# Recommender with ragged histories: shorter user of two in the first group, float32 one-hots in one pass, fused rank lookup, and another order in the last two chunks

**Profile.** How to read it: one execution, slowest core, us unless ns; L and a number is a source line. 1 busy time by engine, 2 the same in 40 slices (tenths; PEclk the granted TensorE clock), 3 DMA queues, 4 the chain that set the end, 5 groups by cost and what they waited for, 6 DMA issues and landing times.

```text
span 1055.8 us, 17052 instructions
## 1 busy us (share of the span) xinstructions
PE 753.4 (71%) x3417; PEld 422.5 (40%) x3418; DVE 674.5 (64%) x2067; ACT 406.2 (38%) x913; POOL 764.7 (72%) x810
## 2 busy tenths in 40 slices
PE   4367787868787887776676877677777674777665
PEld 2144343535343544443343434334344342434433
DVE  7767667676767676657475676757667474664543
ACT  6323544444443433333333444333434243333333
POOL 5756677777777777777777777777777777777770
PEclk9668997989797868888886898888889798877887
DMA  4116211111111111111111111111111111111121
GB/s 147 26 20 22 26 27 27 26 27 26 27 27 27 27 27 27 27 27 26 27 27 26 27 27 27 27 27 27 27 27 27 26 27 27 27 26 27 27 25 3
DMA packets 42615, 30.37 MB, mean 29 GB/s; under 512 B 28704, under 2 KB 28848, under 8 KB 42608
## 3 DMA queue, kind: packets, MB, share of 16 engines
q0 software_dynamic: 25728, 26.40, 15.5%
q1 hardware_dynamic: 16880, 3.90, 1.7%
HBM read 29.79 MB, written 0.01 MB: 28 GB/s over the span
## 4 chain that ended last, share of the span: by engine, by line
POOL 36%; issue 19%; PE 4%; POOLq 3%; DMA 1%; ACT 1%; DVE 1%; ACTq 0%; DVEq 0%; SPq 0%
POOL hist_in L439 36%; POOLq L454 2%; DMA hist_in<-in_table,idx 1%; PE psL L677 1%; PE psL L682 1%; PE psT L665 1%; PE psL L755 1%; ACT hist_pe L510 0%; POOLq L459 0%; PE psS L784 0%; POOLq L452 0%; ACT rows_x L516 0%; PE psX L672 0%; POOLq L456 0%; DMA idx<-rows_all 0%
## 5 line engine op out<-in xcount | busy, mean ns | idle before, releaser
L439 POOL DMA_INDIRECT hist_in<-in_table,idx x804 | 763.4, 950 | 263.9 <-issue 242.0
L677 PE MATMUL psL<-itemT,aw 128*128 (+1 forms) x216 | 150.8, 789 | 9.6 <-ACT itemT L521 9.6
L665 PE MATMUL psT<-cst,hist_pe 128*128 128x128 f32 x432 | 82.6, 322 | 88.9 <-ACT hist_pe L510 88.7
L978 DVE TENSOR_TENSOR pT<-psT,itemT 128x512 f32<-128x512 f32 x108 | 74.7, 692 | 109.2 <-ACT hT L571 78.7
L682 PE MATMUL psL<-hT,aw 128*128 128x512 f32 x216 | 142.9, 749 | 0.0
L992 DVE TENSOR_REDUCE rows_x<-prod 128x585 f32 (+1 forms) x108 | 129.5, 1199 | 17.0 <-DVE prod L987 14.7
L755 PE MATMUL psL<-pT,aw 128*128 128x512 f32 x214 | 129.1, 689 | 7.8 <-DVE pT L978 5.5
L763 PE MATMUL psL<-h,aw 128*64 128x256 f32 x428 | 74.5, 429 | 75.7 <-ACT h L556 75.5
L556 ACT ACTIVATE h<-psL,aw 128x512 f32<-128x512 f32 x107 | 73.5, 687 | 140.8 <-PE psL L755 140.3
L987 DVE TENSOR_TENSOR prod<-rows_x,psS 128x585 f32<-128x585 f32 x108 | 82.8, 766 | 65.7 <-ACT psS L549 36.7
L549 ACT ACTIVATE psS<-score,neg_max 128x9 f32<-128x9 f32 x107 | 29.1, 272 | 201.8 <-DVE neg_max L1109 201.8
(11 more groups left out here) (210 smaller groups left out, 1042.7 us busy)
## 6 DMA issues: line engine op xcount, KB each, us to landing
hist_in<-in_table,idx POOLq DMA_INDIRECT x804, 2.4
idx<-rows_all SPq DMA_DIRECT2D x108, 4.0 KB
hist_nat<-in_history SPq DMA_DIRECT2D x3, 500.0 KB, 6.0
mw<-in_mlp SPq DMA_DIRECT2D x1, 658.5 KB, 7.4
aw<-in_attention SPq DMA_DIRECT2D x1, 420.5 KB, 7.4
cst<-in_consts SPq DMA_DIRECT2D x1, 348.5 KB, 3.1
side_nat<-in_side SPq DMA_DIRECT2D x1, 272.0 KB, 6.7
first<-in_first SPq DMA_DIRECT2D x1, 132.0 KB, 2.3
```

The costliest lines, as they stand in the source:

```text
L439: pool.indirect_dma_start(out=hist_in[:, p, j, :], out_offset=None, in_=a["table"], in_offset=bass.IndirectOffsetOnAxis(ap=idx[p][:, j:j + ...
L665: ins = pe.transpose(psT[:, q * P:(q + 1) * P], hist_pe[:, q * P:(q + 1) * P], ident)
L677: pe.matmul(psL1[:, :].rearrange("p (q n) -> p q n", q=PAIRS), w_item, item, start=True, stop=False)
L978: dve.tensor_tensor(pT[:, :].rearrange("p (q n) -> p q n", q=PAIRS), psT[:, :].rearrange("p (q n) -> p q n", q=PAIRS), item, ALU.mult).the ...
```

**Old kernel.**

- time, median of 3: 1057.76 us (1055.51 to 1059.99)
- the profiled execution: 1057.73 us, span 1055.8 us
- busy: GpSimd (POOL): 764.7 us, 72%
- busy: TensorE (PE): 753.4 us, 71%
- busy: VectorE (DVE): 674.5 us, 64%
- busy: ScalarE (ACT): 406.2 us, 38%
- mean granted TensorE clock: 0.841
- indirect gathers issued on POOL: 804, of 950 ns each
- chunks of compute: 107

**Computes.**

```python
u_emb, i_emb = user_W[user_id], item_W[item_id]
c_emb, d_emb = cat_W[item_category], dur_W[item_dur_bkt]
hist = hist_W[history_seq]                              # 2048 x 200 x 64
tb = broadcast(i_emb)
feat = concatenate([hist, tb, hist * tb, hist - tb])
h = relu(relu(feat @ aW0 + ab0) @ aW1 + ab1)
scores = where(history_seq == 0, -1e9, h @ aW2 + ab2)
pooled = einsum('bl,bld->bd', softmax(scores), hist)
x = concatenate([u_emb, i_emb, c_emb, d_emb, user_dense, item_dense, pooled])
return sigmoid(relu(relu(x @ mW0 + mb0) @ mW1 + mb1) @ mW2 + mb2)
```

**Patch.**

- Group 0 takes from each partition the shorter of its first two users instead of the first; both histories now come with the first load, VectorE counts their rows and blends by a 0/1 factor (`swap`), the ids and the dense side data are swapped likewise, and the longer one takes the place of the second user.
- `pick` and `hot` (one-hots) are float32; the histories, side data and the category table are no longer split into bf16 parts: one float32 matmul where there were three (permute), and one in `look_up`.
- The rank lookup (multiply 128 x 3045, then reduce) becomes 15 fused operations of 203 columns with an accumulated output.
- TensorE's wait for `pick` in chunk 0 moves from ahead of the second layer to `permute`.
- In the last two chunks of a group the second layer and scores come ahead of the work for the next chunk; in the very last group the work for a next chunk is left out, and the pooling of the group is finished before the next one's item is extracted.

```diff
-        v1 = sb("v1", [P, G1, VW], BF16)
-        v2 = sb("v2", [P, G1, VW], BF16)
-        v3 = sb("v3", [P, G1, SW], BF16)
+        moving = sb("moving", [P, G1, VW])
-        pick = sb("pick", [P, G1, P], BF16)
+        pick = sb("pick", [P, G1, P])
-        hot = sb("hot", [P, NV + 1, P], BF16)
+        hot = sb("hot", [P, NV + 1, P])
...
-            chain(dve.tensor_scalar(z_0[:, :], hist_0, float(LAST), -float(NH), ALU.min, ALU.max))
+            chain(dve.tensor_scalar(z_two[:, :, :].rearrange("p k l -> p (k l)"), hist_two, float(LAST), -float(NH),
+                                    ALU.min, ALU.max))
+            dve.tensor_scalar(is_row[:, :, :], z_two[:, :, :], float(LAST), None, ALU.is_lt).then_inc(swap_step, 1)
+            dve.tensor_tensor(apart[:, :], z_two[:, 1, :], z_two[:, 0, :], ALU.subtract).then_inc(swap_step, 1)
+            dve.wait_ge(swap_step, 1)
+            dve.tensor_reduce(rows_of_two[:, :], is_row[:, :, :], AX.X, ALU.add).then_inc(swap_step, 1)
+            dve.wait_ge(swap_step, 3)
+            dve.tensor_tensor(swap[:, :], rows_of_two[:, 1:2], rows_of_two[:, 0:1], ALU.is_lt).then_inc(swap_step, 1)
+            dve.wait_ge(swap_step, 4)
+            dve.scalar_tensor_tensor(out=z_0[:, :], in0=apart[:, :], scalar=swap[:, :], in1=z_two[:, 0, :],
+                                     op0=ALU.mult, op1=ALU.add).then_inc(swap_step, 1)
...
             def permute(g):
 
+                pe.wait_ge(pick_ready, g + 1)
                 pe.wait_ge(moved_ready, g + 1)
                 for k in range(G1):
-                    pe.matmul(psV[:, 0:VW], pick[:, k, :], v1[:, k, :], start=(k == 0), stop=False,
-                              skip_group_check=True)
-                    pe.matmul(psV[:, 0:VW], pick[:, k, :], v2[:, k, :], start=False, stop=False,
-                              skip_group_check=True)
-                    ins = pe.matmul(psV[:, L:VW], pick[:, k, :], v3[:, k, :], start=False, stop=(k == G1 - 1),
-                                    skip_group_check=True)
+                    ins = pe.matmul(psV[:, 0:VW], pick[:, k, :], moving[:, k, :], start=(k == 0), stop=(k == G1 - 1))
                 ins.then_inc(perm_done, 1)
...
-                if kind == 0:
-                    pe.wait_ge(pick_ready, g + 1)
...
+            def chunk_before_last(g, t):
+
+                product(t)
+                second_layer(t)
+                add_item(g)
+                scores(t)
+                next_hist(t)
+                add_hist(t + 1)
+
+            def last_chunk_of(g, t):
+
+                product(t)
+                second_layer(t)
+                scores(t)
+                with pe.If(g < G - 1):
+                    next_hist(t)
+                    turn_item(g + 1)
+                    pe.wait_ge(item_kept, g + 2)
+                    add_item(g + 1)
+                    add_hist(t + 1)
...
-            dve.wait_ge(mlp_loaded, 16)
-            rest_of_tab(1)
-            rest_of_tab(2)
-
-            chain(dve.tensor_tensor(side_rest[:, 1:G, :], rest, v1[:, :, L:VW], ALU.subtract))
-            chain(dve.tensor_copy(v2[:, :, L:VW], side_rest[:, 1:G, :]))
-            dve.tensor_tensor(v3[:, :, :], side_rest[:, 1:G, :], v2[:, :, L:VW], ALU.subtract)
-            dve.wait_ge(z_ready, 9)
-            chain(dve.tensor_tensor(v2[:, :, 0:L], z_nat[:, :, :], v1[:, :, 0:L], ALU.subtract))
-
             dve.wait_ge(ranked_done, 1)
-            chain(dve.tensor_tensor(
-                found[:, :, :], same[:, :, :],
-                psV[:, 0:W + 1].rearrange("p (o c) -> p o c", o=1).broadcast_to([P, G1, W + 1]), ALU.mult))
-            chain(dve.tensor_reduce(rank0[:, :], found[:, :, :], AX.X, ALU.add))
+            for g in range(G1):
+                ins = dve.scalar_tensor_tensor(out=found[:, g, :], in0=levels, scalar=level[:, g + 1:g + 2],
+                                               in1=psV[:, 0:W + 1], op0=ALU.is_equal, op1=ALU.mult,
+                                               accum_out=rank0[:, g:g + 1])
+            chain(ins)
...
                 softmax(t5, last_chunk)
-                dve.wait_ge(landed, t5 + 2)
-                extract(g + 1, dve.compute_val(dve.snap((t5 + 1) % DEPTH)))
-                dve.wait_ge(item_kept, g + 2)
-                times_item(g + 1, t5 + 1)
+                next_half = dve.compute_val(dve.snap(next_before % 2))
+                sum_before(next_before, next_half, dve.compute_val(dve.snap((next_before + 1) % 2)))
+                finish(g + 1, sum_of(next_half), next_before)
+                with dve.If(g < G - 1):
+                    dve.wait_ge(landed, t5 + 2)
+                    extract(g + 1, dve.compute_val(dve.snap((t5 + 1) % DEPTH)))
+                    dve.wait_ge(item_kept, g + 2)
+                    times_item(g + 1, t5 + 1)
```

More of the change, by code:

```diff
@@ L18 @@
 DEPTH = 4
-MIN_CHUNKS = DEPTH + 1
+MIN_CHUNKS = DEPTH + 2
 PAD_KEY = 0.25
@@ L102, in sem @@
             return ctx.enter_context(nc.semaphore(name))
-        first = sb("first", [P, 4 * G + L], I32)
+        first = sb("first", [P, 4 * G + 2 * L], I32)
         ids_nat = first[:, 0:4 * G].rearrange("p (k g) -> p k g", k=4)
-        hist_0 = first[:, 4 * G:4 * G + L]
+        hist_two = first[:, 4 * G:4 * G + 2 * L]
         hist_nat = sb("hist_nat", [P, G, L], I32)
@@ L188, in build @@
         key = sb("key", [P, W])
+        z_two = sb("z_two", [P, 2, L])
+        is_row = sb("is_row", [P, 2, L])
+        rows_of_two = sb("rows_of_two", [P, 2])
+        swap = sb("swap", [P, 1])
+        swap_neg = sb("swap_neg", [P, 1])
+        keep_own = sb("keep_own", [P, 1])
+        apart = sb("apart", [P, L])
+        apart_ids = sb("apart_ids", [P, 4])
+        own_side = sb("own_side", [P, 2, SW])
+        other_side = sb("other_side", [P, 1, SW])
         z_0 = sb("z_0", [P, L])
@@ L204, in build @@
         item_first = sb("item_first", [P, 1])
+        has_sum = sb("has_sum", [P, 1])
         has_last = sb("has_last", [P, 1])
@@ L267, in build @@
         side_loaded = sem("side_loaded")
+        side_ready = sem("side_ready")
+        swap_step = sem("swap_step")
+        swapped = sem("swapped")
         plan_loaded = sem("plan_loaded")
@@ L287, in build @@
         bias_read = sem("bias_read")
-        tab_step = sem("tab_step")
-        tab_rested = sem("tab_rested")
+        counted = sem("counted")
         pick_ready = sem("pick_ready")
@@ L469, in _ @@
             act.wait_ge(consts_loaded, 16)
-            act.wait_ge(first_loaded, 16)
-            act.activation(sign_in[:, 0, :], hist_0, ACT.Sign, bias=c_below, scale=-1.0).then_inc(signs_ready, 1)
+            act.activation(count_ps, iota, ACT.Copy).then_inc(counted, 1)
+            act.wait_ge(swapped, 1)
             for k in range(1, 4):
@@ L538, in _ @@
                 keep_item(z)
+            act.wait_ge(ui_ready, 1)
+            copy_rows(0, 0)
             act.wait_ge(mlp_loaded, 16)
[L540 to L544, removed]
             def weigh(t):
@@ L549, in weigh, with next_copy, next_hist, next_rows @@
                 act.activation(e9, score9[:, :], ACT.Exp, bias=neg_max[:, :]).then_inc(weighted, 1)
-            def chunk(g, t, kind, last=False):
-                other = act.snap((t + 1) % 2)
-                at = act.snap((t + 1) % DEPTH)
+            def next_copy(t):
+                act.wait_ge(landed, t + 2)
+                act.wait_ge(transposed, t + 1)
+                copy_hist(act.snap((t + 1) % DEPTH))
+            def next_hist(t):
+                act.wait_ge(transposed, t + 2)
+                act.activation(hT[:, :], psT[:, :], ACT.Copy).then_inc(hT_ready, 1)
+            def next_rows(t):
+                act.wait_ge(pooled, t + 2)
+                copy_rows(act.snap((t + 1) % DEPTH), act.snap((t + 1) % 2))
+            def first_layer(t):
                 act.wait_ge(l1_done, t + 1)
                 act.activation(h1[:, :], psL1[:, :], ACT.Relu, bias=b0).then_inc(h1_ready, 1)
+            def second_layer(t):
+                act.wait_ge(l2_done, t + 1)
+                act.activation(h2[:, :], psL2[:, 0:N // 2], ACT.Relu, bias=b1).then_inc(h2_ready, 1)
+            def chunk(g, t, kind):
+                first_layer(t)
                 if kind == 0:
@@ L577, in chunk @@
                     act.activation(ids_pe[:, :], side_of(g + 1, S_CAT, S_CAT + 2), ACT.Copy).then_inc(ids_ready, 1)
[L579 to L586, removed]
+                next_rows(t)
+                weigh(t)
                 if kind == 0:
@@ L598, in chunk, with chunk_before_last @@
                     act.wait_ge(cd_done, g + 1)
-                    act.activation(cd_T[:, :], psX[0:3 * CD, 2 * P:3 * P], ACT.Copy).then_inc(cd_ready, 1)
+                    act.activation(cd_T[:, :], psX[0:CD, 2 * P:3 * P], ACT.Copy).then_inc(cd_ready, 1)
+            def chunk_before_last(t):
+                first_layer(t)
+                second_layer(t)
+                weigh(t)
+                next_copy(t)
+                next_hist(t)
```

(157 more changed lines are left out.)

60 lines of the change are left out of this document (21 added, 39 removed).

**Estimate beforehand.** The prediction took the kernel to be bound by the issue of gathers on POOL, 1.25 us each. Rows 5.5 us, setup about 9 us and tail 5 us summed to 19.5 us saved, for 1038 us, between 1028 and 1048.

**Outcome.** Run time went up by 8.2%.

| | before | changed |
|---|---|---|
| median | 1057.38 us (1055.51 to 1059.99) | 1146.25 us (1138.66 to 1147.05) |
| ratio | | 1.082, 95% interval 1.078 to 1.087 |
| span of the profiled execution | 1055.8 us | 1136.9 us |
| gathers on POOL | 804 | 796 |
| chunks of compute | 107 | 107 |

A forecast was written before the change was run, and what follows sets the result against it.

The forecast's parts named there:

- The step that failed: Between start and end: POOL never waits, so the dearer float32 permutation on TensorE should hide, at no cost.
- done early: At the tail: scores of the chunk before the dummy chunk done early, part of the 5 us less expected there.
- Rows: Gathers on POOL: about 798 remain; counted from POOL's last wait, 4 or 5 fewer are left, 5.5 us.
- Setup: VectorE's work before chunk 0: one-hots about 7 us sooner, compute and POOL's release about 9 us sooner.
- Tail: From the last landing to the pooled vector, 16.2 us before: 5 us less expected.
- The prediction's counter-case: Float32 permutation, 4 us more TensorE time in 16 groups: unless buffers absorb it, 64 us back, about 1100 us; slower 0.04.
- the forecast 19.5: Whole kernel: the gain in us summed from rows 5.5, setup about 9 and tail 5.

**Why the prediction was wrong.**

The main cause of the slowdown is the new order of the last two chunks of every group. With that order alone put back the changed kernel took 1052.2 us instead of 1146.25; the new order alone, put into the kernel before, made that slower by a factor of 1.041 (1.035 to 1.047), 43 us. The float32 permutation is second: put back to bf16 alone it gave 24.5 us, beside the old order only 3.7.

**The step that failed: "Between start and end POOL never waits, so the dearer float32 permutation should hide", and the order of the last two chunks counted at the very tail alone.** That POOL did not wait before says that compute was fast enough; it doesn't say by how much. The room had to be worked out, and in the six-chunk groups it was about 2 us a group: such a group took 53.0 us of compute from exponential to exponential, against 55 us for 44 gathers of 1.25 us, the number counted in such a group of the changed kernel. In the later, longer groups there was more: ScalarE waited for landed rows 36 times there, 89.5 us in all, the first time at 365.61 us. The changed kernel's compute takes 64.7 us for a six-chunk group, ScalarE never waits for landed rows, POOL runs into compute, and POOL's waits for rows and row lists grew from 15.2 to 111.9 us over the kernel.

**What the order did.** The prediction took from the new order only that scores are "done early", which is a gain for a single chunk with nothing behind it. In a pipeline it takes the overlap away. Before, ScalarE copied the next chunk's rows between the two layers of the present one, and TensorE transposed them ahead of its scores. Now the copy waits for the present chunk's exponential, so the last chunk starts only when the one before is done: its exponential comes 10.7 us behind instead of 4.3. With the chunk before the last alone put back the kernel took 1078.8 us. Behind the last chunk, VectorE now multiplies, sums and finishes the pooling, 2.7 us (236.94 to 239.65 us), before it extracts the next group's item, on which the next group's first product waits. With the last chunk alone put back the kernel took 1104.7 us, and from the exponential of a group's last chunk to that of the next group's chunk 1 it was 23.6 us (231.24 to 254.82) instead of 26.7. In the serial stretch TensorE idles between dependent steps and the granted clock is 0.53 to 0.54, where it had been 1.00 and 0.84; a first-layer matmul of 512 columns that took 1.10 us at the full clock took 2.08 us there. What the clock alone costs was not run apart; over the whole execution the mean granted clock was 0.857, against 0.841 before.

**Rows: right.** 6 gathers fewer were forecast net ("about 798 remain"), and 796 were issued, 8 fewer. Group 0 went from nine chunks to seven; the last group went from eight to nine, which fits the longest user having moved there. The number of chunks stayed at 107.

**Setup: right up to the one-hots.** They were forecast about 7 us sooner and came 8.1 us sooner (51.49 against 59.56 us), with 2.7 us for the swap ahead of the first gather (3 forecast), and at 110 us the changed kernel is 10 gathers ahead. That this would end the kernel about 9 us sooner did not come true (below). The fused rank lookup took 0.35 us a piece from start to start, 0.33 forecast.

**Tail: wrong in sign.** 5 us less was forecast from the last landing to the pooled vector. In the changed kernel the last exponential comes 9.5 us behind the one before (before: 5.3), since the last chunk is serial there too; from the last exponential to the pooled vector it is 3.3 us instead of 5.8. The last gather to the end of the span is 33.9 us against 27.6 before. Four chunks' exponentials come behind the last gather there (1105.98 to 1125.11 us), two before (1037.09 and 1042.38 us), so compute is further behind POOL at the end. With the old order back it is still 30.8 us. The last group's ninth chunk, if its gathers are few, would leave compute more to do behind the last of them; that was not run apart.

**The float32 permutation: direction right, size too large.** The prediction's counter-case priced it at 4 us a group, 64 us in all, and ended at about 1100 us; that the measured time lies on this side is not due to this cause, which gave back 24.5 us. The permutation takes 6.10 us in one piece, where at the full clock it had taken 3.4 us (244.73 to 248.11 us in the kernel before), 2.7 us more a group. The Trainium skill (FP8 and Floating Point Precision, TensorE Precision Notes) says that true float32 takes 4 passes through the array. An estimate from that page's figure: the columns streamed for each of the 15 one-hots go from 234 + 234 + 34 = 502 to 4 x 234 = 936, a factor of 1.86. The trace agrees with 6.10 / 3.4 = 1.8.

**Where the forecast gain went.** Even with the old order, only 3 us of the forecast 19.5 remain (1052.2 against 1055.5 us). In that kernel the last gather is issued 9.8 us sooner than before, and 8 gathers fewer are worth 8 x 1.25 = 10 us by themselves, so the setup's head start has come to nothing: POOL still waits 15.9 us for rows and row lists (10.2 and 5.7) against 15.2 before, now mostly at the borders of the early, short groups, where compute takes 57.9 us (214.79 to 272.72) against POOL's 55. The tail takes 3.2 us more instead of 5 less. With the bf16 permutation and the old order together the kernel took 1048.5 us, 7 us less than before.

Two parts of the change stay in every kernel that was run from it and were not tried by themselves. The category lookup in float32 takes 3.48 us of TensorE in one group (255.16 us, with the old order) where the bf16 one took 1.35 us (266.55 us, before), and ScalarE's waits for its result grew from 25.0 to 62.7 us over the kernel. The gathering of the logits now comes ahead of the next one-hots, and VectorE's waits for TensorE there grew from 0.5 to 46.7 us in the changed kernel. What the two cost in time stays open; with both in place, the old order and the bf16 permutation, the kernel is still 7 us faster than before.

**What to carry to other kernels.**

An engine that never waits may have almost no slack behind it: work out, stage by stage, the time the other engines need for one round against the time it needs itself, before hiding new work there. A view of the other side tells the same: while the engines behind it wait for what it delivers, there is room (here 89.5 us, none of it ahead of 365 us). Reordering a loop body so that a chunk finishes sooner is a gain only where nothing follows; elsewhere it takes the next chunk's first steps out of the present one's gaps, and the cost is the whole dependent chain. Where the very last round deserves another order, it can be given to that round alone; that was not run here.

**What the runs showed of the hardware that was not expected.**

- The last chunk, run serially, took 10.7 us from exponential to exponential against 4.3 us overlapped, and its 512-column first-layer product with the rows took 2.08 us at a granted clock of 0.54 against 1.10 us at 1.00, 1.0 us more.
- Waits of one producer show up under several releasers: the same late compute appeared as 60.9 us of waits for a list of rows and 51.0 us for copied rows, and putting the order back cut both (to 10.2 and 5.7 us).
